# Eight cores, gated cross attention: context prepared inside the first pass, weight products between the passes

## Chip, cores and metric

One Trainium2 chip, all 8 cores run the same program, each with its own eighth of the 1024 tokens placed first. The metric is the device time of the slowest core in microseconds (us).

## The reference, cut to what matters

```
# x (1024,128); ctx (6404,128); layer 0: slot attention over the context, 3 iterations, then experts
Pn = rmsnorm(ctx, input_norm_w);  k = Pn @ Wk.T;  v = Pn @ Wv.T
slots = layernorm(x)                              # every one of the 1024 tokens is a slot
for _ in range(3):
    q = rmsnorm(slots, slot_norm_w) @ Wq.T
    attn = softmax(q @ k.T * SCALE, over the slots)
    attn = attn / (sum of attn over the context + EPS)
    slots = gru_cell(attn @ v, slots)
x = x + tanh(g0) * slots
x = x + tanh(g1) * experts(layernorm(x))          # 64 small experts
x = x + tanh(g2) * cross_attention(layernorm(x), layernorm(ctx))   # 16 heads of 64
x = x + tanh(g3) * experts(layernorm(x))          # 8 experts
```

The softmax is over the slots, so each core computes the first two iterations for all 1024 slots, and the third for its own 128. The cross attention needs `Wq_h @ Wk_h.T` and `Wv_h @ Wo_h` of each head, which depend on weights alone, and the layer-normed context in rows and transposed.

## The kernel before

The 6404 context rows are 51 tiles of 128 (`UT`), the last one partly filled. Slots lie transposed, 128 x 1024.

`prologue` (L210) is a block of its own. SP issues all loads in order: x (L275), the context in four chunks (L281), slot weights (L283), five small tensors (L285), four 512 KB weights of the cross attention (L288), the first experts' weights (L289, 4.2 MB). DVE takes mean and variance of every row (`stats`), ACT takes square roots with the Sqrt table, DVE takes reciprocals (`scales`), ACT and POOL scale the rows (L511, L306), PE transposes them in groups of four tiles (`turn`, L428), ACT writes the high fp16 part `pth` (L517), DVE the low part `ptl` (L384). Between the chunks stand the slots themselves (layer-normed x, transposed), the first queries (L466, L554, L410), the products of the slot weights (L450, L452) and those of the cross attention (`join`, L436, and their sum, L479). The block ends when all engines are through; only then does `slot_attention` start.

`slot_attention` (L568) runs three passes (`it`) over the 51 tiles. A step j of the first two passes is, per engine:

- PE: `values(j)`, 8 slot tiles times three products: exponentials' high part times high rows (L704), times low rows (L711), low exponentials times high rows (L718); then `scores(j + 3)`, six matmuls of 512 columns (L681 to L683) into two banks of PSUM, two pairs of banks in turn; then, at some steps, `turn_ln`, two transposes of a layer-normed context tile.
- DVE: `shift(j + 1)`, the maximum (L949) and its negative (L952); `scaled(j)`, the reciprocal of the sum (L960), a copy of a turned layer-norm tile (L978), the low rows `vl` (L971).
- ACT: exponentials with their sum (L831), high rows `vh` (L837), at some steps the high part of a layer-norm row (L823).
- POOL: low exponentials `el` (L925), at the same steps the low part of that row (L895, L899).

Buffers of exponentials, `vh` and `vl` are four deep (`R`). The layer-norm rows and turns fall on every second step of the first two passes (23 each) and every eighth of the third (5). The order on every engine is written out by hand; semaphores join the engines. Behind a pass stand the averages, the gates (L739) and ten matmuls on zeros that keep PE busy (`keep_awake`, L61), then squares, roots and queries of the next pass (L169, L173, L188), nine zeroing matmuls for the sums (L733) and the scores. In the third pass (`own`) the value work is a single tile, and each step does a gate product ahead of its values where one is due (L757).

Of the kernel before, what the change touches and what calls it, by code (L numbers as in the profile page):

```python
# [6 lines left out]
FP32 = mybir.dt.float32  # L7
# [79 lines left out]
def build(nc, a, out):  # L87
    with ExitStack() as stack:
# [29 lines left out]
        k.ld_x, k.ld_small, k.ld_slot_w, k.ld_w0, k.ld_join = (k.sem(f"ld_{n}") for n in ("x", "small", "slot_w", "w0", "join"))  # L118

        with ExitStack() as l0:  # L120
# [10 lines left out]
            with ExitStack() as pro:  # L131
                prologue(k, pro, a, q)
            with ExitStack() as at:
                slot_attention(k, at, q)
# [11 lines left out]
CHUNKS = [(0, 8), (8, 20), (20, 36), (36, UT)]  # L146
# [63 lines left out]
def prologue(k, scope, a, q):  # L210
# [3 lines left out]
    nc, ps = k.nc, k.ps  # L214
    w = k.slot_w
    wq, wk, wv = (w[:, D * n:D * n + D] for n in range(3))
    wih = w[:, 3 * D:6 * D]
    wqv_t = k.sb("slot_wqv_t", [P, 2 * D], FP32, scope)
    x_st = k.sb("n0_stats", [P, TT, 6], FP32, scope)
    x_mv = k.sb("n0_mv", [P, TT, 2], FP32, scope)  # L220
    x_sc = k.sb("n0_scale", [P, 2, TT], FP32, scope)
    x_rt = k.sb("n0_root", [P, 2, TT], FP32, scope)

    x_ms = k.sb("n0_mean_squares", [P, TT], FP32, scope)
    x_rs = k.sb("n0_rms_scale", [P, 3, TT], FP32, scope)
    st = k.sb("ctx_stats", [P, UT, 6], FP32, scope)
    mv = k.sb("ctx_mv", [P, UT, 2], FP32, scope)
    msq = k.sb("ctx_msq", [P, 2, UT], FP32, scope)
    root = k.sb("ctx_roots", [P, 2, UT], FP32, scope)
    recips = k.sb("ctx_root_recips", [P, 2, UT], FP32, scope)  # L230
    rms_v = k.sb("ctx_rms_v", [P, UT], FP32, scope)
    mask = k.sb("row_mask", [P, 1], FP32, scope)


    free = k.n_rows[:, :, :, :].rearrange("p t a d -> p (t a d)").bitcast(FP32)
    wq_t, wk_t, wv_t, wo, xn = (free[:, INNER * n:INNER * (n + 1)].rearrange("p (c d) -> p c d", d=D) for n in range(5))
    xr = free[:, 5 * INNER:5 * INNER + TT * D].rearrange("p (i d) -> p i d", d=D)
    wvo_sum = k.sb("wvo_sum", [P, D], FP32, scope)
    bias_b = wqv_t[:, 0:TO]
# [21 lines left out]
    def joined(which, r):  # L261

        return [(odd, slice(DH * odd, DH * odd + DH), JOIN[which][r] + odd) for odd in range(2)]

    def on_pool(j):

        return j % 5 in (1, 3)
# [1460 lines left out]
```

## Time and profile before

| | us |
|---|---|
| median of 3 runs (lowest, highest) | 845.82 (844.06, 846.95) |
| profiled execution, its time | 846.1 |
| its span, slowest of 8 cores (others from 837.5) | 844.4 |
| PE busy | 804.8 (95%) |
| DVE busy | 559.6 (66%) |
| POOL busy | 493.6 (58%) |
| ACT busy | 473.5 (56%) |
| DMA traffic | 18.37 MB |

Busy time is the time in which an engine had an instruction under way. Matmuls are pipelined and overlap, so PE's busy time is not its peak rate. Times in the rows below are on the slowest core, from its span's start.

### The profile page before, as it was taken

What the parts mean: (1) busy time and instruction counts of PE and PEld (TensorE: products, weight loads), DVE (VectorE), ACT (ScalarE), POOL (GpSimd) and SP (SyncE); (2) the same over time, 40 slices, a digit from 0 to 9 for tenths busy, and PEclk for the clock granted to TensorE, in tenths of its full rate; (3) what the DMA queues carried; (4) which work ended last, traced back from release to release, by engine and by line L of the source; (5) the groups of instructions that cost most, each with busy time, mean ns of one, the idle gap of its engine ahead of it and who ended that gap; (6) DMA issues with size and microseconds to landing.
All of it is one profiled execution on the core that took longest, in us unless ns stands there. A gap on an engine that the chain in (4) does not pass through costs nothing. (4 is left out here: it accounts for less than half of the span.)

```text
span 844.4 us, 16635 instructions; the slowest of 8 cores (837.5 to 844.4 us)
## 1 busy us (share of the span) xinstructions
PE 804.8 (95%) x6116; PEld 490.8 (58%) x6136; DVE 559.6 (66%) x1250; ACT 473.5 (56%) x959; POOL 493.6 (58%) x578
## 2 busy tenths in 40 slices
PE   3679999999999999999998999999999999999998
PEld 2557777775577777745444667555444444444458
DVE  6858888885788888769996487873665376511133
ACT  4656666666566666569997555335333433444441
POOL 3438888882688888528883036445444545555520
PEclk9899999999999999999999999999999999999999
DMA  8900000000000000000001600000000000000000
GB/s 211 295 16 2 2 1 2 2 2 2 1 2 2 2 2 2 2 1 2 1 2 38 262 1 2 1 1 1 1 1 1 0 1 1 1 1 0 1 1 4
DMA packets 11265, 18.37 MB, mean 22 GB/s; under 512 B 944, under 2 KB 10672, under 8 KB 10800
## 3 DMA queue, kind: packets, MB, share of 16 engines
q1 hardware_dynamic: 11184, 17.32, 6.7%
q8 instruction: 48, 0.79, 0.4%
q14 instruction: 33, 0.27, 0.1%
HBM read 17.25 MB, written 0.07 MB: 21 GB/s over the span
## 5 line engine op out<-in xcount | busy, mean ns | idle before, releaser
L1606 POOL TENSOR_TENSOR x_exps_lo<-x_exps 128x512 f16<-128x512 f32 (+2 forms) x204 | 171.0, 841 | 179.8 <-ACT x_exps L1590 140.1
L1590 ACT ACTIVATE x_exps<-ps 128x512 f32<-128x512 f32 (+2 forms) x255 | 130.0, 512 | 181.1 <-PE ps L1520 180.6
L925 POOL TENSOR_TENSOR slot_exps_lo<-slot_exps 128x1024 f16<-128x1024 f32 (+1 forms) x102 | 189.0, 1853 | 58.9 <-ACT slot_exps L831 58.9
L949 DVE TENSOR_REDUCE slot_mx<-ps 128x1 f32<-128x1024 f32 x153 | 185.9, 1215 | 13.6 <-PE ps L683 10.2
L831 ACT ACTIVATE slot_exps<-ps,slot_nb 128x1024 f32<-128x1024 f32 x153 | 168.4, 1100 | 10.9 <-DVE slot_nb L952 9.4
L1628 DVE TENSOR_REDUCE run_max<-ps 128x1 f32<-128x512 f32 (+1 forms) x208 | 130.2, 665 | 50.9 <-PE ps L1493 48.8
L837 ACT ACTIVATE slot_vh<-ctx_rows,slot_rec 128x129 f16<-128x129 f32 x153 | 61.3, 401 | 104.6 <-DVE slot_rec L960 104.6
L681 PE MATMUL ps<-slot_qh,ctx_rms_t_hi 128*128 128x512 f16 x302 | 114.6, 380 | 3.4 <-ACT slot_exps L831 3.1
L683 PE MATMUL ps<-slot_qh,ctx_rms_t_lo 128*128 128x512 f16 x302 | 114.5, 379 | 0.0
L682 PE MATMUL ps<-slot_ql,ctx_rms_t_hi 128*128 128x512 f16 x302 | 114.5, 379 | 0.0
L971 DVE SCALAR_TENSOR_TENSOR slot_vl<-ctx_rows,slot_rec,slot_vh 128x129 f16<-128x129 f32 x102 | 64.5, 632 | 39.3 <-ACT slot_vh L837 39.3
L1619 DVE TENSOR_TENSOR x_exps_lo<-x_exps 128x512 f16<-128x512 f32 (+1 forms) x51 | 33.2, 652 | 83.9 <-PE ps L1532 73.0
L1530 PE MATMUL ps<-x_exps,ctx_ln_rows 128*128 128x512 bf16 (+2 forms) x254 | 86.7, 341 | 1.2
L1520 PE MATMUL ps<-q_shifted_hi,ctx_ln_t 128*128 128x512 f16 (+2 forms) x255 | 85.7, 336 | 0.0
L1532 PE MATMUL ps<-x_exps_lo,ctx_ln_rows 128*128 128x512 f16 (+2 forms) x255 | 85.3, 334 | 0.3 <-POOL x_exps_lo L1606 0.2
L1519 PE MATMUL ps<-q_shifted_lo,ctx_ln_t 128*128 128x512 f16 (+2 forms) x255 | 85.5, 336 | 0.0
L1518 PE MATMUL ps<-q_shifted_hi,ctx_ln_t 128*128 128x512 f16 (+2 forms) x255 | 85.3, 335 | 0.1
L1529 PE MATMUL ps<-x_exps,ctx_ln_rows 128*128 128x512 bf16 (+2 forms) x236 | 80.1, 339 | 0.0
L711 PE MATMUL ps<-slot_vl,slot_exps 128*128 128x129 f16 x851 | 73.6, 221 | 1.1 <-DVE slot_vl L985 0.5
L704 PE MATMUL ps<-slot_vh,slot_exps 128*128 128x129 f16 x851 | 73.1, 221 | 0.1
L718 PE MATMUL ps<-slot_vh,slot_exps_lo 128*128 128x129 f16 x851 | 73.1, 221 | 0.0
L1493 PE MATMUL ps<-ctx_ln_t,q_hi 128*128 128x512 f16 (+1 forms) x208 | 69.3, 372 | 1.0 <-ACT q_hi L1569 0.5
(251 smaller groups left out, 1196.4 us busy)
## 6 DMA issues: line engine op xcount, KB each, us to landing
ffn_w<-in_ffn_w SPq DMA_DIRECT2D x1, 6144.0 KB, 21.1
ffn_w<-in_ffn_w SPq DMA_DIRECT2D x1, 4224.0 KB, 21.0
ctx_rows<-in_ctx SPq DMA_DIRECT2D x1, 1024.0 KB, 12.0
ctx_rows<-in_ctx SPq DMA_DIRECT2D x1, 896.0 KB, 10.6
ctx_rows<-in_ctx SPq DMA_DIRECT2D x1, 768.0 KB, 7.7
slot_w<-in_slot_w SPq DMA_DIRECT2D x1, 576.0 KB, 8.5
x_rows<-in_x SPq DMA_DIRECT2D x1, 512.0 KB, 6.1
ctx_rows<-in_ctx SPq DMA_DIRECT2D x1, 512.0 KB, 7.7
```

Of the source, the lines that this page charges most:

```text
L681: pe.matmul(o, k.pth[:, tile(j)], qh[:, half(h)], start=True, stop=False)
L682: pe.matmul(o, k.pth[:, tile(j)], ql[:, half(h)], start=False, stop=False)
L683: ins = pe.matmul(o, k.ptl[:, tile(j)], qh[:, half(h)], start=False, stop=True)
L831: act.activation(e[:, j % R, :].rearrange("p (h n) -> p h n", h=2), ps[:, b:b + 2, :], ACT.Exp, bias=nb[:, j % R, :], accum_out=sums[:, j ...
L925: pool.tensor_tensor(el[:, q, at], e[:, q, at], top(e[:, q, at]), ALU.subtract).then_inc(el_ready, 1)
L949: m_chain(dve.tensor_reduce(mx[:, q, :], ps[:, b:b + 2, :], AX.XY, ALU.max))
L1519: pe.matmul(o, k.n_t[:, j, 0, :], ql[:, b, w], start=False, stop=False)
L1520: pe.matmul(o, k.n_t[:, j, 1, :], qh[:, b, w], start=False, stop=True).then_inc(s_ready, 1)
L1530: pe.matmul(o, k.n_rows[:, j, 1, :], eh, start=False, stop=False)
L1590: act.activation(e[:, u % R, 0:w], ps[:, u % NSB, 0:w], ACT.Exp).then_inc(exp_done, 1)
L1606: pool.tensor_tensor(el[:, q, 0:w], e[:, q, 0:w], top(e[:, q, 0:w]), ALU.subtract).then_inc(pool_low, 1)
L1628: dve.tensor_reduce(runmax[:, h, g:g + 1], ps[:, bank(use), 0:keys], AX.X, ALU.max).then_inc(side_free, 1)
```

## The change

The block `prologue` is gone. Two classes take its work, and `slot_attention` calls them inside its own block.

`Opening` prepares slots, first queries, and context tiles 0 to 11 ahead of the first pass; the other tiles at set steps of that pass: statistics in `STATS`, squares on POOL, roots by Ln and Exp on ACT (one table for all), scales on POOL, scaled rows on ACT, turns of four tiles on PE through bank 7 in `TURNS`, high part two steps later, low part three steps later. The slots are transposed at steps 3 and 44, the input weight product is at step 46. The tokens of other cores are loaded in another order.

`Joins` has the products of the cross attention's weights. Their inputs are loaded into the second half of the first experts' weights (`FIRST` = 17 of 33 chunks), whose own load waits for the last product. Two rounds of products stand behind the gate of pass 1 and two behind that of pass 2.

Besides: in the first two passes the value products are in the order high rows, low exponentials, low rows (not in the last two steps). Layer-norm rows: 20 in the first pass (every second step from 10), 31 in the second, none in the third; turns: none, 43 (steps 5 to 47), 8. In the third pass the last values stand ahead of the last gate product, and there are fewer matmuls on zeros.

```diff
+class Joins:
+    def total(self, pe):
+        for c in range(INNER // P):
+            ins = pe.matmul(self.k.ps[:, self.SUM_BANK, 0:D], self.wv_t[:, c, :], self.wo[:, c, :], start=c == 0, stop=c == INNER // P - 1)
+        ins.then_inc(self.sum_ps, 1)
+    def product(self, pe, n):
+        which, r = self.ROUNDS[n]
+        lhs, rhs = (self.wv_t, self.wo) if which == "vo" else (self.wq_t, self.wk_t)
...
+        for s in range(INNER // P // 2):
+            c = r * (INNER // P // 2) + s
+            for odd, bank in enumerate(self.BANKS[n]):
+                at = slice(DH * odd, DH * odd + DH)
+                ins = pe.matmul(self.k.ps[:, bank, tile(s)], lhs[at, c, :], rhs[at, c, :], start=True, stop=True)
...
-CHUNKS = [(0, 8), (8, 20), (20, 36), (36, UT)]
+CHUNKS = [(0, 8), (8, 12), (12, 20), (20, 36), (36, UT)]
...
+class Opening:
+    HEAD = {0: 2, 1: 7}
+    TURNS = {0: 2, 5: 3, **{9 + 4 * n: 4 + n for n in range(G - 4)}}
+    SLOTS = {3: 0, 44: 1}
+    STATS = {**{n: (14 + 3 * n, min(17 + 3 * n, 36)) for n in range(8)}, **{8 + n: (36 + n, 37 + n) for n in range(UT - 36)}}
+    SQUARES, ROOTS, SCALES = {1: 2, 7: 3, 22: 4}, {2: 2, 8: 3, 23: 4}, {2: 2, 8: 3, 23: 4}
+    LN_SCALES = {1: 0, 3: 1, 5: 2, 10: 3, 25: 4}
...
+        sp.dma_start(k.x[:, 0, :], a["x"][0:P, :]).then_inc(k.ld_x, 16)
+        sp.dma_start(k.x[:, 1:TT, :], a["x"][P:T, :].rearrange("(p i) d -> p i d", i=TT - 1)).then_inc(k.ld_x, 16)
...
+    def gpsimd(self, pool):
...
+        pool.wait_ge(self.xr_scaled, 1)
+        for i in range(1, TT, 2):
+            pool.tensor_scalar(self.xr[:, i, :], k.x[:, i, :], self.x_rs[:, 1, i:i + 1], self.x_rs[:, 2, i:i + 1],
+                               ALU.mult, ALU.add).then_inc(self.xr_pool, 1)
+        pool.wait_ge(self.scaled, 1)
+        self.rows_beside(pool, 0)
+        self.squares_beside(pool, 1)
+        self.slot_rows(pool, range(0, 2))
+        self.scales(pool, chain, 1)
+        pool.wait_ge(self.scaled, 2)
+        self.rows_beside(pool, 1)
+        self.slot_rows(pool, range(2, TT))
...
+    def squares_beside(self, pool, c):
...
+        pool.wait_ge(self.aggr_done, hi)
+        pool.tensor_scalar(msq[:, 1, lo:hi], mv[:, lo:hi, 1], 1e-5, None, ALU.add)
+        self.pool_chain(pool.tensor_tensor(msq[:, 0, lo:hi], mv[:, lo:hi, 0], mv[:, lo:hi, 0], ALU.mult))
+        self.pool_chain(pool.tensor_tensor(msq[:, 0, lo:hi], msq[:, 0, lo:hi], mv[:, lo:hi, 1], ALU.add))
+        pool.tensor_scalar(msq[:, 0, lo:hi], msq[:, 0, lo:hi], 1e-6, None, ALU.add).then_inc(self.msq_ready, 1)
...
+    def vector_gap(self, dve, j):
+        if j == 0:
+            self.low(dve, 1)
+        elif j - 3 in self.TURNS:
+            self.low(dve, self.TURNS[j - 3])
+        if j in self.STATS:
...
+            self.stats(dve, lo, hi)
...
+    def roots(self, act, c):
...
+        self.act_chain(act.activation(self.lg[:, :, lo:hi], self.msq[:, :, lo:hi], ACT.Ln))
+        act.activation(self.recips[:, :, lo:hi], self.lg[:, :, lo:hi], ACT.Exp, scale=-0.5)
+        act.activation(self.root[:, lo:hi], self.lg[:, 0, lo:hi], ACT.Exp, scale=0.5).then_inc(self.roots_done, 1)
...
 def slot_attention(k, scope, sq, a):
...
+                    pe.wait_ge(joins.copied[2 * it - 2], 2)
+                    if it == 1:
+                        joins.total(pe)
+                    else:
+                        keep_awake(k, pe, Joins.SUM_BANK, AWAKE)
...
+                    if not own and j < UT - 2:
+                        pe.wait_ge(el_ready, n0 + j + 1)
+                        for i in tiles(it):
+                            pe.matmul(acc[i], el[:, q, tile(i)], vh[:, q, :], start=False, stop=False, skip_group_check=True)
+                        pe.wait_ge(vl_ready, n0 + j + 1)
+                        for i in tiles(it):
+                            ins = pe.matmul(acc[i], top(e[:, q, tile(i)]), vl[:, q, :], start=False, stop=False, skip_group_check=True)
+                        ins.then_inc(pv_done, 1)
+                        return
...
-                        if j >= 1:
+                        if j == UT:
+                            values(j - 1)
+                            early_gates(j - 1)
+                        elif j >= 1:
                             early_gates(j - 1)
                             values(j - 1)
...
-                        if j >= UT - AWAKE_LAST:
+                        if j >= UT - 3 and j != UT - 1:
...
-                keep_awake(k, pe, GZ, AWAKE_OWN if own else AWAKE_GATES)
+                if own:
+                    keep_awake(k, pe, GZ, AWAKE_OWN)
+                else:
+                    keep_awake(k, pe, GZ, 3)
+                    pe.wait_ge(nz_ready, gates_before(it) + 1)
+                    joins.product(pe, 2 * it)
+                    pe.wait_ge(rh_ready, gates_before(it) + 2)
+                    joins.product(pe, 2 * it + 1)
...
                         exps(j)
+                        if not it:
+                            opening.scalar_gap(act, j)
                         rows_high(j)
-                        ln_high(ln_tile(it, j))
+                        if not it:
+                            opening.scalar_step(act, j)
+                        ln_high(ln_row(it, j))
```

In `slot_attention`, the opening's `gpsimd_step` follows POOL's low exponentials of a step, and `vector_gap` stands on DVE between the reciprocal and the low rows. Ahead of the first step PE has 24, 5, 4 and 3 matmuls on zeros in the opening.

## Rows read from the trace of the kernel before

**Rows 1.** Page, part 1: busy us, share of span, instructions.

```profile
PE 804.8 (95%) x6116; PEld 490.8 (58%) x6136; DVE 559.6 (66%) x1250; ACT 473.5 (56%) x959; POOL 493.6 (58%) x578
```

**Rows 2.** Busy time by stage, columns: stretch, length, engines, PE clock, DMA, GB/s.

```profile
0.00:51.70 51.70, 26.98 (x159) 20.79 (x160) 32.87 (x191) 32.07 (x79) 16.38 (x37) 0.90 0.77 213
51.70:193.00 141.30, 139.64 (x1553) 101.36 (x1554) 113.23 (x228) 85.41 (x177) 117.08 (x97) 1.00 0.01 2
...
213.00:353.00 140.00, 138.35 (x1540) 100.31 (x1539) 113.29 (x230) 85.07 (x177) 116.38 (x97) 1.00 0.01 2
...
374.00:452.00 78.00, 77.32 (x462) 38.19 (x462) 75.41 (x175) 73.81 (x157) 62.49 (x131) 1.00 0.00 1
```

**Rows 3.** Timeline, opening: start, us, engine, line, operation, tiles, count.

```profile
6.91 1.64 DVE L325 BATCH_NORM_STATS2 n_stats<-x_rows 128x6 f32<-128x128 f32 x8 [5.51 <-DMA x_rows<-in_x]
...
9.96 3.19 ACT L495 ACTIVATE ctx_ln_rows<-x_rows,n_scale 128x128 f32<-128x128 f32 x8 [0.47 <-DVE n_scale L331]
...
26.52 1.88 PE L466 MATMUL ps<-slot_exps,slot_wqk 128*128 128x512 f32 x4
...
52.35 0.38 PE L681 MATMUL ps<-slot_qh,ctx_rms_t_hi 128*128 128x512 f16 x1
```

**Rows 4.** By line, min/median/max ns; then two rows of the timeline.

```profile
L311 POOL TENSOR_SCALAR ctx_ln_rows<-x_rows,n_rms_scale x8: 442/445/461, 16.1 to 19.1; 128x128 f32<-128x128 f32 x8
...
L384 DVE SCALAR_TENSOR_TENSOR ctx_rms_t_lo<-ps,ctx_rms_t_hi x13: 545/680/691, 25.2 to 48.7; 128x512 f16<-128x512 f32 x12, 128x384 f16<-128x384 f32 x1
...
L306 POOL TENSOR_SCALAR ctx_rows<-ctx_rows,ctx_rms_v x20: 598/604/627, 14.3 to 41.2; 128x128 f32<-128x128 f32 x20
...
39.49 2.24 PE L436 MATMUL ps<-ctx_ln_rows 64*128 64x128 f32 x32
...
41.66 1.86 PE L428 MATMUL ps<-ident,ctx_rows 128*128 128x128 f32 x15
```

**Rows 5.** Timeline of two steps of the first pass.

```profile
120.79 0.22 PE L727 MATMUL ps<-ident_h,ctx_ln_rows 128*128 128x128 f16 x1
...
120.91 0.62 PE L704 MATMUL ps<-slot_vh,slot_exps 128*128 128x129 f16 x8
...
124.70 1.89 POOL L925 TENSOR_TENSOR slot_exps_lo<-slot_exps 128x1024 f16<-128x1024 f32 x1 [0.26 <-ACT slot_exps L831]
...
125.82 0.92 DVE L971 SCALAR_TENSOR_TENSOR slot_vl<-ctx_rows,slot_rec,slot_vh 128x129 f16<-128x129 f32 x1 [0.54 <-ACT slot_vh L837]
...
126.35 0.62 PE L704 MATMUL ps<-slot_vh,slot_exps 128*128 128x129 f16 x8
...
126.80 0.63 PE L711 MATMUL ps<-slot_vl,slot_exps 128*128 128x129 f16 x8
```

**Rows 6.** By line, first pass: count, busy us, mean ns, idle before.

```profile
L895 POOL TENSOR_SCALAR ctx_ln_f<-ctx_rows,ctx_ln_r,ctx_ln_m 128x128 f32<-128x128 f32 x23 | 13.2, 574 | 0.0
...
L899 POOL TENSOR_TENSOR ctx_ln_rows<-ctx_ln_f,ctx_ln_rows 128x128 f16<-128x128 f32 x23 | 9.9, 428 | 1.9
...
L978 DVE TENSOR_SCALAR ctx_ln_t<-ps 128x256 f16<-128x256 f32 x23 | 9.3, 405 | 0.0
```

**Rows 7.** Timeline between the first two passes.

```profile
205.02 2.32 PE L61 MATMUL ps<-zero_h 128*128 128x512 f16 x10
...
207.18 1.02 PE L169 MATMUL ps<-slots_t,slot_wqk 128*128 128x512 f32 x2
...
211.02 2.11 PE L733 MATMUL ps<-zero_h 128*128 128x512 f16 x9
```

**Rows 8.** Timeline of the third pass's end.

```profile
454.18 0.70 DVE L985 SCALAR_TENSOR_TENSOR slot_vl<-ctx_rows,slot_rec,slot_vh 128x129 f16<-128x129 f32 x2 [0.20 <-ACT slot_vh L837]
...
454.79 0.81 PE L61 MATMUL ps<-zero_h 128*128 128x512 f16 x3
...
455.44 0.38 PE L739 MATMUL ps<-slots_t,slot_w 128*128 128x128 f32 x2
```

**Rows 9.** Busy time of 5 us of the opening, columns as in rows 2.

```profile
35.00:40.00 5.00, 5.00 (x30) 4.45 (x30) 2.44 (x11) 3.46 (x7) 1.74 (x3) 0.51 1.01 324
```

More of the change, by code:

```diff
@@ L571, in slot_attention @@
+def slot_attention(k, scope, sq, a):
     nc, ps, slots = k.nc, k.ps, k.slots
@@ L664, in scores @@
                         pe.wait_ge(exp_done, n0 + j - held + 1)
+                    if not it and j % GT == 0:
+                        pe.wait_ge(opening.low_done, j // GT + 1)
                     if j == 0 and it:
@@ L751, in _ @@
                     scores(j)
+                    if not it and j == 0:
+                        opening.turn(pe, 1)
+                if not it:
+                    pe.wait_ge(opening.xr_copied, 2)
+                    pe.wait_ge(opening.w_copied, 1)
+                else:
+                    pe.wait_ge(joins.copied[2 * it - 1], 2)
+                zero_sums()
+                if it == 1:
+                    joins.const(pe)
                 if own:
@@ L772, in _ @@
                             scores(j + LEAD)
-                        turn_ln(ln_tile(it, j - 2))
+                        if not it and (j in opening.TURNS or j in opening.SLOTS or j == opening.WVI_STEP or ln_turn(it, j) is not None):
+                            opening.bank_free(pe, j)
+                            if sum(step < j for step in LN_STEPS[0]):
+                                pe.wait_ge(nt_done, sum(step < j for step in LN_STEPS[0]))
+                            opening.tensor_step(pe, j)
+                        turn_ln(ln_turn(it, j))
                 if not own:
                     pe.wait_ge(nt_done, sum(LN_COUNT[:it + 1]))
+                    pe.wait_ge(opening.w_copied, 2)
                     gate(GH, 2, 1, True, True, True)
@@ L805, in _ @@
         def _(act):
+            opening.scalar(act)
             for it in range(NITER):
@@ L812, in _ @@
                     sq.highs(act, it)
+                    for odd in range(2):
+                        joins.act_copy(act, 2 * it - 1, odd)
                 def turned_ln(n):
@@ L886, in _ @@
         def _(pool):
+            opening.gpsimd(pool)
             for it in range(NITER):
@@ L925, in _ @@
                     pool.tensor_tensor(el[:, q, at], e[:, q, at], top(e[:, q, at]), ALU.subtract).then_inc(el_ready, 1)
-                    ln_low(ln_tile(it, j))
+                    if not it:
+                        opening.gpsimd_step(pool, j)
+                    ln_low(ln_row(it, j))
                 for h, at in enumerate(halves(it)):
```

727 lines of the change are left out of this document (403 added, 324 removed).

## The prediction

> **What bounds the kernel now.** I read the page's busy times first [rows 1]: TensorE (PE) is busy in 95% of the span, no other engine in more than 66%. Then the busy time by stage [rows 2]. It splits the kernel into the opening (0 to 51.7 us), the first and second pass of slot attention (141.3 and 140.0 us with PE busy in nearly all of it), the third, shorter pass and what follows, which the diff hardly touches. In the opening PE is busy for 27 of 51.7 us, DVE for 32.9, ACT for 32.1, POOL for 16.4: nobody is full, it is a chain over engines and loads. The first score matmul stands at 52.35 us [rows 3].
>
> Then one pair of steps of the first pass [rows 5]. The value matmuls of one step start at 120.91, those two steps later at 126.35: 5.44 us for two steps, with one turned layer-norm row (120.79 to 120.91, 0.12 us). So a plain step is (5.44 - 0.12) / 2 = 2.66 us of PE issue, and PE waits for nothing: the two long passes are bound by PE, and work put into them costs what it costs PE, as long as the other engines keep up. Of those POOL is the fullest, 117 of 141 us [rows 2].
>
> **A. The opening.** The new kernel prepares only what the first steps need: slots, the query weights, tiles 0 to 3, then 4 to 11; the other tiles and all weight products of the cross attention leave. The chain, by rows of before:
> - The statistics of x start at 6.91 (its load was issued at 0.80). The new load has seven eighths of x in runs of 3.5 KB instead of 0.5 KB; bounds 4.5 and 6.9, I take 6.0. From there to the scaled rows is 3.05 us in before (6.91 to 9.96) [rows 3]; ahead of the second scaling stand two small ACT operations in place of one twice, statistics of four tiles (0.28 us each, by the eight of x: 1.64 us and their aggregation) and two small DVE operations: 11.1 us.
> - Eight tiles of x, shared by ACT (0.40 each, [rows 3]) and POOL (0.445, [rows 4]), with the query weight's copy between: 13.1. Transposes of the second half: 13.6. Meanwhile DVE does four more tiles' statistics and the squares; two copies from PSUM of 0.65 with the scales of chunk 0 between: 14.9.
> - Rows 0 to 3, two on ACT and two on POOL (0.604 each [rows 4]) from 14.2: 15.5. Four transposes, then the second query product (1.88 for two, 0.94 each [rows 3]): 17.0. High and low parts of tiles 0 to 3 (0.68 at most each [rows 4]) and of the queries run beside it and end about 17.6 to 18.5.
>
> The first score thus starts about 18.0 instead of 52.35: -34.3 us. From both sides: 16 (x landed at 4.5, nothing waits for the five small loads, issued behind the first context load) and 22 (small loads at 12.3 and every hand-over 0.1 later than I count).
>
> **B. What the first pass takes over on PE.** Tiles 4 to 50 are 47 transposes, the slots 8 more. Fifteen of them took 1.86 us, 0.124 each [rows 4]: 55 x 0.124 = 6.8. The input weight product of 384 columns is under the 0.94 of 512: 0.7. The 23 turned layer-norm rows leave: -23 x 0.12 = -2.8 [rows 5]. Sum +4.7 us.
>
> **C. The first steps are not PE's.** POOL enters the pass late: behind four context rows, squares, two slot rows, scales, two more context rows and six slot rows (6 x 0.445) it starts its first low exponentials at about 23.5, where the exponentials end at 22.4: +1.1. In steps 0 to 7 DVE has three tiles of statistics a step: 1.21 maximum, 0.3 of small ones, 0.95 statistics, 0.36 low rows is 2.8, against 2.66. Low rows can't run beside POOL's low exponentials: POOL's ran from 124.70 to 126.59, DVE's low rows from 125.82 to 126.74, 0.92 us instead of 0.36, ended 0.15 behind POOL [rows 5]. POOL has 1.89 plus about 1 us of squares, scales and layer-norm scales in steps 1, 3, 5 and 7. No row of before shows these small POOL operations; the bounds are 0.1 and the 0.445 of a whole tile, I take 0.2. Together about 0.35 a step over eight steps, 2.9. Sum +4.0 us; bounds 0 (all of it hidden by the three steps of lead) and 12 (half a microsecond in each of the 23 steps that have statistics).
> The Trainium skill, "SBUF — State Buffer", section "SBUF: two separate sides", says that the port pair that VectorE and GpSimd share is an exclusive lock, held for a whole instruction. The trace agrees (0.92 us and the end 0.15 us behind POOL's, above); by that rule the low rows and POOL's work add up instead of overlapping, which is the first rival below; without it C is its lower bound, and the time 820.
>
> **D. Between the passes.** The weight products stand behind the gate, in place of seven of the ten idle-time matmuls that run from 205.02 to the slots' products at 207.18, 0.216 each [rows 7]. Two rounds of eight took 2.24 us, 1.12 each [rows 4]. Gate ended 205.02, three idle ones 0.65, two rounds 2.24, a start delayed by 0.1: about 208.0 instead of 207.18. The roots' chain behind it moves by about 0.7. The sum of eight products (0.22 each by the own-gate matmul [rows 8], 1.8 us) takes the place of nine zeroing matmuls (from 211.02, 9 x 0.216 = 1.9 [rows 7]), which come back as three behind the first scores, 0.65, plus one product; the start of a pass has some idle PE, so 0.4 of this shows. DVE's and ACT's copies of the products (two of about 0.65) lie in waits of theirs for the roots and the first maximum. 1.1 us a gap, two gaps: +2.2; bounds 0.5 and 5.
>
> **E. Second pass.** 43 turned rows for 23: +20 x 0.12 = +2.4. DVE copies one each step (0.405 [rows 6]): 20 x 0.4 = 8 us more on its 113 of 140, and mostly in its wait for ACT's high rows. POOL gets 31 layer-norm rows for 23, 1.0 us each [rows 6]: 51 x 1.89 + 31 = 127 of 140 us. It fits; bounds 2.4 and 10.
> The new order, low exponentials ahead of low rows, wants the former 0.45 earlier, by the eight matmuls from 126.35 to 126.80 [rows 5]: at 126.80. They were done at 126.59, 0.21 before. The low rows, which ended at 126.74, get until 127.25. I cost this at nothing, both signs open by 1 us.
>
> **Waits that are added.** POOL waits in steps 1, 7 and 22 for DVE's aggregated statistics; behind that wait its next low exponentials are queued, and PE waits for those: this is in C. ACT waits in steps 2, 8 and 23 for POOL's squares, with the next exponentials behind it; it has 1.6 us of work in a step of 2.66 (85 of 141 us [rows 2]), so a wait under 1 us is covered, and costs its length beyond that. PE waits for each group's low part (one step of room by the table of steps) and for the copied products behind the scores. SP waits for the products before it loads the rest of the first feed-forward weights; nothing else is queued behind it until the third pass has ended.
>
> **F. Third pass and end.** ACT loses five high rows and gets three turned rows more: -0.3. The last values move ahead of a gate product (0.22) and of three idle matmuls (454.79 to 455.44) [rows 8]; their low rows are ready at 454.88: -0.7. Sum -1.0. The first feed-forward weights' second half is loaded during the third pass (2 MB, and the load of 4.2 MB landed in 21 us) long before its use: 0.
>
> **Sum.** -34.3 + 4.7 + 4.0 + 2.2 + 2.4 - 1.0 = -22.0 us. The profiled execution took 846.1 us with a span of 844.4, 0.3 above the median of 845.8, so I forecast from it: **824 us**.
>
> **Rivals.**
> 1. *DVE and POOL hold the whole first half of the first pass.* For: the lock above, three statistics a step, POOL at 83% before anything is added. Against: the other half of POOL's old load (23 layer-norm rows) falls to 20. If POOL's 1.89, the low rows' 0.36, the 0.15 between them and 0.7 of added small work simply follow each other, a step is 3.1, 0.44 over PE's 2.66; in the 23 steps with statistics that is 10 us in place of C's 4: 830 us.
> 2. *The opening's chain is longer.* PE works in short pieces there; in before the granted clock was 0.51, the 1.2 GHz level, between 35 and 40 us, behind a stretch of waits [rows 9]. At that level the first scores take twice their 0.216, 2.5 us over five; with small loads landing at 12.3 the first score comes at 22: 830 us. The Trainium skill, "TensorE: Matmul & The Clock Gate", section "What's actually happening", says that an idle PE drops to half rate and needs sustained work to come back; the row agrees, and the new opening has 36 idle-time matmuls against it.
> 3. *The starved steps are hidden.* The lead of three steps swallows C, and x lands at 4.5: 818 us.
> 4. *Slower.* Low exponentials first makes PE wait for POOL in every step with a layer-norm row: 1.89 + 1.0 + the lock's 0.36 = 3.25 against 2.66, and if the debt isn't paid back in the steps between, 51 rows cost 0.6 each, 31 us: -22 + 31 gives 855. It decides from 0.22 us a step over 102 steps. Against it: before, PE showed no wait with the same POOL work, and the spare 0.21 is re-made after one wait, as POOL and ACT then stand earlier against PE.
> 5. *The gain isn't there*, as the first steps wait for the last tiles' load or for all scales: 846. The diff has a wait by chunk for each, so hardly.
>
> **Chances.** Forecast 0.56 (its own range 819 to 829), rival 1 0.17, rival 2 0.12, rival 3 0.09, rival 4 0.04, rival 5 0.02. About 0.3% is what a measurement of this kernel can tell from no change. Faster 0.94, within it 0.02, slower 0.04. The range 816 to 834 takes in rivals 1 to 3.
>
> **What would show it.** In the timeline of after: the first score at 16 to 22; the exponentials' spacing in steps 0 to 8 over 2.9 us (C) or near 2.7 (rival 3), and from step 24 at 2.66 plus transposes; in the second pass 2.78 a step with no wait of PE for low exponentials (rival 4 has them in each row step); the first score behind the gate about 1 us later than the 20 us between the passes of before; last values some 0.7 us nearer to the last exponentials. The forecast fails if PE waits for POOL through the passes or if the opening ends behind 22.

## The result and the profile after

The changed kernel's profiled execution took 820.82 us, its span is 819.1 us (core 4, the slowest). Before, these were 846.1 and 844.4. In part of the executions of either kernel TensorE's granted clock is 0.81 for some 150 us behind 440 us, which adds 20 to 25 us (on one chip the changed kernel took 845.0 to 845.7 in all of ten executions with it, the kernel before 843.3 to 845.3 in the three of nineteen without it); the times above, and their ratio of 0.9707 (95% interval 0.969 to 0.9725), are of executions without it. The forecast was 824 (own range 819 to 829): the sign and the size came out as said, 3 us too high.

The first part of the page after, against [rows 1], shows TensorE (PE) at 98% instead of 95%. Its busy time fell by 3 us only. What went away is mostly time in which PE stood idle.

```profile
PE 801.6 (98%) x6147; PEld 487.1 (59%) x6147; DVE 560.7 (68%) x1214; ACT 474.0 (58%) x976; POOL 492.9 (60%) x616
```

I cut both spans at the same instructions, read from the timelines of the two slowest cores: the first score matmul, the first gate product behind the last values of a pass, the first score of the next pass, the slots' last transpose.

| stretch | before | after | difference | forecast |
|---|---|---|---|---|
| span's start to first score | 52.35 | 18.10 | -34.25 | A -34.3 |
| first pass, to the gate product | 144.18 | 150.68 | +6.50 | B + C +8.7 |
| gap to the second pass's first score | 16.43 | 16.55 | +0.12 | D, half: +1.1 |
| second pass, to the gate product | 144.17 | 147.69 | +3.52 | E +2.4 |
| gap to the third pass's first score | 16.44 | 16.91 | +0.47 | D, half: +1.1 |
| third pass, to the last transpose | 86.70 | 85.01 | -1.69 | F -1.0 |
| rest | 384.13 | 384.16 | +0.03 | 0 |
| sum | 844.4 | 819.1 | -25.3 | -22.0 |

The opening after, from the timeline (start, us, engine, line, operation; it answers to [rows 3]):

```profile
7.51 1.65 DVE L439 BATCH_NORM_STATS2 n_stats<-x_rows 128x6 f32<-128x128 f32 x8 [6.03 <-DMA x_rows<-in_x]
...
12.12 1.76 POOL L382 TENSOR_SCALAR ctx_ln_rows<-x_rows,n_rms_scale 128x128 f32<-128x128 f32 x4 [9.93 <-DVE n_rms_scale L453]
...
14.02 0.63 PE L562 MATMUL ps<-ident,ctx_ln_rows 128*128 128x128 f32 x4 [0.26 <-ACT ctx_ln_rows L619]
14.70 1.10 PE L566 MATMUL ps<-slot_exps,slot_wqk 128*128 128x512 f32 x2
...
14.79 1.42 POOL L397 TENSOR_SCALAR ctx_rows<-ctx_rows,ctx_rms_v 128x128 f32<-128x128 f32 x4 [0.91 <-DVE ctx_rms_v L498]
...
17.36 0.68 DVE L527 SCALAR_TENSOR_TENSOR ctx_rms_t_lo<-ps,ctx_rms_t_hi 128x512 f16<-128x512 f32 x1
...
18.10 0.39 PE L819 MATMUL ps<-slot_qh,ctx_rms_t_hi 128*128 128x512 f16 x1 [0.30 <-DVE ctx_rms_t_lo L527]
```

The chain is the one that the forecast walked, but it starts 1.5 us later (7.51 against 6.0) and takes 10.6 us instead of 12.0.

A point that one core hides: before, the eight cores took 837.5 to 844.4 us and had their first score at 45.3 to 52.4; after, 817.4 to 819.1 and 16.4 to 18.1. In before, a weight load landed late on the slowest core and the matmuls behind it ran at half rate. These rows are core 1's (span 837.5), then core 2's:

```profile
29.83 1.16 PE L436 MATMUL ps<-ctx_ln_rows 64*128 64x128 f32 x16 [2.64 <-DMA ctx_ln_rows<-in_wq_t]
30.92 1.97 PE L428 MATMUL ps<-ident,ctx_rows 128*128 128x128 f32 x16
```

```profile
33.88 2.08 PE L436 MATMUL ps<-ctx_ln_rows 64*128 64x128 f32 x16 [5.48 <-DMA ctx_ln_rows<-in_wq_t]
35.89 3.67 PE L428 MATMUL ps<-ident,ctx_rows 128*128 128x128 f32 x16
```

The same sixteen transposes take 1.97 us on the one and 3.67 on the other, whose granted clock is 0.51 there [rows 9]. So about 20 us of the gain are there between the fastest cores too (837.5 and 817.4), and the other 5 or so exist because the metric is the slowest core and the new opening has no such wait.

The first pass after, its largest waits of PE (engine, tile and line, released by, us in all, times, longest):

```profile
PE ps L846 <- POOL slot_exps_lo L1113: 1.5, 4, 0.5
PE ps L819 <- ACT slot_exps L1015: 1.0, 1, 1.0
PE ps L819 <- DVE ctx_rms_t_lo L527: 0.3, 1, 0.3
```

The third of these lies ahead of the first score, in the opening. Before had 1.4 for the exponentials at the start and 0.2 for low rows. And a step with four transposes (0.43 us from the first to the values behind them), one that waits for POOL, and one whose wait is too short for the view:

```profile
52.81 0.60 PE L578 MATMUL ps<-ident,ctx_rows 128*128 128x128 f32 x4
53.24 0.62 PE L842 MATMUL ps<-slot_vh,slot_exps 128*128 128x129 f16 x8
...
55.90 0.62 PE L842 MATMUL ps<-slot_vh,slot_exps 128*128 128x129 f16 x8
56.81 0.63 PE L846 MATMUL ps<-slot_vh,slot_exps_lo 128*128 128x129 f16 x8 [0.29 <-POOL slot_exps_lo L1113]
...
107.68 0.62 PE L842 MATMUL ps<-slot_vh,slot_exps 128*128 128x129 f16 x8
108.30 0.63 PE L846 MATMUL ps<-slot_vh,slot_exps_lo 128*128 128x129 f16 x8
```

Eight such matmuls go out in 0.46 us, so the second group could start 0.46 behind the first. At 56.81 it starts 0.91 behind, at 108.30 it starts 0.62 behind, and this 0.16 stands in no row of waits. Read so, from start to start, PE's value matmuls were held up by 2.75 us in nine steps of the first pass after, where the view lists 1.5 in four, and by 0.53 in two steps before. The waits of the experiments below are given as the view lists them, and this sum beside them where it says more.

Since the steps are so regular, I took the starts of the first value matmul of each step as a clock. From the first to the last of them (50 in the trace): first pass 134.16 us before, 140.00 after; second pass 134.14 before, 136.35 after. Before, they stand 2.77 and 2.67 apart in turn (a step with a turned row, one without); after, 2.66 in plain steps and 3.10 with four transposes in the first pass, 2.77 in the second from its seventh step on.

### The profile page after: what moved, and what is told of

Its sections match the earlier page's. It is cut to its first block and busy times, and to the rows that moved or that the text cites. A ratio compares the mean times of both kernels' runs of the same rounds, so it can differ in the third digit from the quotient of the medians.

```text
span 819.1 us, 16781 instructions; the slowest of 8 cores (817.4 to 819.1 us)
## 1 busy us (share of the span) xinstructions
PE 801.6 (98%) x6147; PEld 487.1 (59%) x6147; DVE 560.7 (68%) x1214; ACT 474.0 (58%) x976; POOL 492.9 (60%) x616
## 5 line engine op out<-in xcount | busy, mean ns | idle before, releaser
L1732 PE MATMUL ps<-x_exps,ctx_ln_rows 128*128 128x512 bf16 (+2 forms) x255 | 87.5, 343 | 0.0
L1733 PE MATMUL ps<-x_exps,ctx_ln_rows 128*128 128x512 bf16 (+2 forms) x255 | 87.1, 341 | 0.0
L1172 DVE SCALAR_TENSOR_TENSOR slot_vl<-ctx_rows,slot_rec,slot_vh 128x129 f16<-128x129 f32 x102 | 67.7, 664 | 24.9 <-ACT slot_vh L1021 23.2
L842 PEld LDWEIGHTS ps<-slot_vh,slot_exps 128*128 128x128 bf16 x851 | 56.8, 98 | 17.6 <-issue 1.4
L846 PE MATMUL ps<-slot_vh,slot_exps_lo 128*128 128x129 f16 x784 | 60.8, 221 | 1.6 <-POOL slot_exps_lo L1113 1.5
```

The costliest lines, as they stand in the source:

```text
L842: pe.matmul(acc[i], top(e[:, q, tile(i)]), vh[:, q, :], start=False, stop=False, skip_group_check=True)
L1732: pe.matmul(o, k.n_rows[:, j, 0, :], eh, start=j == 0, stop=False)
L1733: pe.matmul(o, k.n_rows[:, j, 1, :], eh, start=False, stop=False)
```

## The experiments

Whole times can't be compared here, as most runs have the stretch at 0.81 that the section on the result names, behind all stages that the change touches. So I compare stages: P1 is first score to first score of the second pass, P2 from there to the third pass's first score, P3 from there to the slots' last transpose (P2 and P3 meet at the last start among that first score's high-row matmuls, 350.6 in after). Their clock is 1.00, and they repeat within 0.2 us from core to core, but for the two experiments with a range. Each row is read from one execution, on its eight cores.

| kernel | first score, cores | P1 | P2 | P3 |
|---|---|---|---|---|
| before | 45.3 to 52.4 | 160.6 | 161.0 | 86.3 |
| after | 16.4 to 18.1 | 167.2 | 165.2 | 84.4 |
| 1 old value order | 16.3 to 17.3 | 168.1 | 165.4 | 84.4 |
| 2 late start | 19.2 to 22.0 | 167.1 to 169.9 | 165.2 | 84.3 |
| 3 narrow statistics | 16.2 to 17.7 | 166.8 | 165.2 | 84.4 |
| 4 few products | 16.5 to 17.7 | 166.6 | 164.9 | 84.4 |
| 5 control | 16.0 to 17.6 | 167.2 | 165.2 | 84.4 |
| 6 zeroing earlier | 16.4 to 17.6 | 167.2 | 164.5 | 84.4 |
| 7 short runs of x | 17.0 to 19.9 | 167.2 | 165.2 | 84.4 |
| 8 no idle matmuls | 17.6 to 19.0 | 167.2 to 168.2 | 165.2 | 84.4 |
| 9 old end | 16.6 to 17.7 | 167.2 | 165.2 | 85.0 |
| 10 turned twice | 16.3 to 17.6 | 170.8 | 165.3 | 84.4 |
| 11 rows in the second pass | 16.3 to 17.7 | 165.4 | 168.0 | 84.4 |
| 12 turns in the third pass | 16.3 to 17.6 | 167.2 | 163.8 | 112.0 |

**Control.**

> The changed kernel as it stands, beside the next three on one chip, so that stages of equal clock can be compared. Theory: opening 16.3 to 18.1 us to the first score matmul, first pass (first score to the first score of the second pass) 166.8 to 167.3 us, second to third 165.3, third to the slots' last transpose 84.3, rest 384.2 at full clock. Rival (the earlier run was a lucky one): stages differ from these by more than 0.5 us at full clock.

The stages are those of the first run within 0.1 us. The granted clock behind them, on its core 2 (stretch, length, busy time and instructions of PE, PEld, DVE, ACT, POOL, PE's clock, DMA share, GB/s):

```profile
500.00:550.00 50.00, 50.00 (x283) 27.89 (x281) 31.24 (x53) 18.02 (x42) 22.31 (x32) 0.81 0.00 1
```

**1. The value order undone** (question: is low exponentials first worth something, or nothing as E says?).

```diff
-                    if not own and j < UT - 2:
-                        ... high rows, low exponentials, low rows; return
```

> The changed kernel with the value products of the first two passes in the old order (high rows, low rows, low exponentials). Theory (the order costs or gives nothing, as PE waits only 1.5 us in the first pass of after): within 1 us of after, 820 to 822, with POOL's waits of PE (four of 0.3 to 0.5) gone and some for the low rows in their place. Rival (the new order is what lets PE run on in steps full of small POOL and DVE work, as the low rows end behind POOL's low exponentials): slower by 3 us or more, in the first pass. Other rival (the new order is what makes PE wait): faster by about 1.5 us.

P1 grew by 0.85 us, P2 by 0.15. In the first pass PE now waits for DVE's low rows instead:

```profile
PE ps L849 <- DVE slot_vl L1163: 2.0, 5, 0.5
```

So the new order takes the first pass from 2.0 us of waits in five places to 1.5 in four; from start to start the hold-ups fall from 3.60 to 2.75, which is all of the 0.85. In the second pass it is nearly free. It was costed at 0 with a margin of 1 us, which holds.

**2. PE waits for all context loads** (question: do late loads hold the first steps?).

```diff
+                if not it:
+                    pe.wait_ge(k.ld_ctx[len(CHUNKS) - 1], 32)
```

> The changed kernel, with PE waiting ahead of the first scores until all context tiles have landed (about 24 to 28 us by the issue at 17.4 and the landing of before). Theory (the gain of the opening is the start of the first score, one to one): first score at 24 to 28, the span longer than after's 819.1 by that shift less what POOL, DVE and ACT get done meanwhile, so 5 to 9 us more, 825 to 828. Rival (the first pass after an early start is starved of prepared tiles, so that a later start is made good): under 3 us more.

The loads had landed earlier than I expected, so the first scores came at 19.2 to 22.0 us and not at 24 to 28. P1 didn't shrink by more than 0.1 us on any core: loads don't hold the steps, and a later start is not made good. On core 0, whose wait was 2.49 us, P1 was 167.1. On the others it grew, by 2.7 us on core 1. Core 1's timeline, and its busy time with the clock in the last but two columns:

```profile
21.35 0.61 PE L819 MATMUL ps<-slot_qh,ctx_rms_t_hi 128*128 128x512 f16 x1 [4.38 <-DMA ctx_rows<-in_ctx]
21.75 0.63 PE L820 MATMUL ps<-slot_ql,ctx_rms_t_hi 128*128 128x512 f16 x1
...
27.41 0.38 PE L820 MATMUL ps<-slot_ql,ctx_rms_t_hi 128*128 128x512 f16 x1
```

```profile
22.00:24.00 2.00, 2.00 (x6) 0.80 (x5) 0.00 (x0) 0.00 (x0) 0.00 (x0) 0.50 0.99 257
```

Behind an idle time of 4.38 us matmuls come 0.43 us apart, the 1.2 GHz level, until 27 us, then 0.22. Twelve scores and four transposes took 5.8 us, on core 0 3.0. Core 1's first values stand 1.85 us further behind its first score than core 0's, as a part of the slow matmuls falls into the wait for the exponentials; the next three steps, with a wait of 0.86 us for POOL, add 0.94. This is the forecast's second rival, made on purpose: a late load can cost its wait and up to 2.7 us on top. The new opening leaves PE no such wait: P1 of after is the same within 0.1 us on all eight cores.

**3. Statistics over 16 of the 128 columns from tile 14 on.**

```diff
-            dve.bn_stats(self.st[:, j, :], self.k.rows[:, j, 0:D])
+            dve.bn_stats(self.st[:, j, :], self.k.rows[:, j, 0:D if j < 14 else 16])
```

> The changed kernel, with the statistics inside the first pass taken over 16 of the 128 columns (from tile 14 on), which leaves part of the computation out. DVE gets back about 0.12 us a tile, 0.35 a step in steps 0 to 7. Theory (the starved steps are POOL's squares and scales and the low exponentials behind them, not DVE's statistics): less than 0.5 us faster. Rival (DVE's three tiles of statistics a step set the pace of the first eight steps): 1.5 to 3 us faster.

P1 lost 0.4 us of the 6.6 that it had grown by: one of the four waits for POOL went (1.2 us in 3). The reading of the rows for the statistics is not what holds the steps; DVE's other new work, the sums behind the statistics and the low parts, is still there.

**4. Two of eight products in each round, one of eight of the sum;** the others are left out.

```diff
-        for c in range(INNER // P):
+        for c in range(1):
...
-        for s in range(INNER // P // 2):
+        for s in range(1):
```

> The changed kernel with two of each eight weight products between the passes, and one of the eight of the sum: most of the cross attention's weight products are left out. Theory (the products take the place of idle-time matmuls, and behind the gate 12 products of 0.14 us are on the path to the mean squares, 0.62 us of wait for them in after): 1.0 to 1.6 us faster over both gaps. Rival (they lie wholly in the wait for the table load, the square and the roots): no change, under 0.3 us. Other rival (their copies on DVE and ACT delay the start too, which this leaves in): gap times shrink but the scores do not start earlier.

P1 lost 0.65 and P2 0.35 us, less than the 1.0 to 1.6 that I expected of both, though some 6 of every 8 products are gone (two rounds took 2.06 us, the sum 1.95, in after). Where the sum stood, the first score now waits:

```profile
183.05 0.39 PE L807 MATMUL ps<-slot_qh,ctx_rms_t_hi 128*128 128x512 f16 x1 [0.99 <-ACT slot_qh L277]
```

So the sum lies in a wait for the queries' high part that is there anyway, and the rounds cost their part beyond the idle-time matmuls that they replaced.

**6. Zeroing (and the constant's product) ahead of the third scores.**

```diff
                 for j in range(LEAD):
+                    if j == LEAD - 1:
+                        ... wait for the copies; zero_sums(); joins.const(pe) in pass 2
                     scores(j)
```

> The three zeroing matmuls (and the constant's product in the second pass) stand ahead of the third scores instead of behind them. Theory (D): behind the third scores they lie on the path from the exponentials to the first values, about 0.65 us in the first pass and 0.8 in the second, and ahead of them they fill PE's wait: stages of 166.6 instead of 167.2 and 164.9 instead of 165.3 us, 1.0 us of the whole. Rival 1: PE's queue is what bounds the start, each stage is as before within 0.1 us. Rival 2: the third scores come late and hold up the exponentials of step 2, each stage 0.3 us longer.

P2 lost 0.7 us, P1 nothing. In the second pass the matmuls moved into PE's wait for the first exponentials. In the first they did too (1.0 fell to 0.4), but what was won there was waited for again behind it: the waits for POOL went from 1.5 in 4 places to 1.9 in 5, and the hold-ups from start to start from 2.75 to 3.45.

**7. x in runs of 0.5 KB.**

```diff
-        ... a["x"][P:T, :].rearrange("(p i) d -> p i d", i=TT - 1)
+        ... a["x"][P:T, :].rearrange("(i p) d -> p i d", p=P)
```

> Seven eighths of x are loaded in runs of 0.5 KB as before the change, which permutes the slots' rows against the output. Theory (A): the long runs landed later, so the statistics of x start at about 6.9 instead of 7.5 us and the first score 0.5 us earlier than in the control. Rival 1: the landing is set by other traffic, within 0.1 us of the control. Rival 2: my forecast's step, long runs land sooner: statistics 0.9 us later than in the control.

My theory fell. In this kernel the long runs are the earlier ones. Over the eight cores the statistics of x start at 5.5 to 9.3 us (median 7.3), in the control at 5.4 to 7.0 (median 6.2). I had built the theory on core 4 of the profiled execution, whose 7.5 is simply the latest of eight (5.6 to 7.5, median 6.6). Against the kernel before the long runs won nothing, though: there, with runs of 0.5 KB and another order of loads, the eight cores started at 4.9 to 7.3 (median 5.8). What sets the landing is not separated. Everywhere the first score follows these statistics by 10.5 to 11.5 us.

**8. No idle-time matmuls in the opening.**

```diff
-        keep_awake(k, pe, self.Q_BANK, 24)
...
-        keep_awake(k, pe, self.XR_BANK, 3)
```

> The 36 matmuls on zeros of the opening are left out. Theory: PE is granted its full clock from the first score on all the same only if it was kept busy, so without them the opening's transposes and query products and the first scores run at the 1.2 GHz level: the query products take twice as long (about 1 us more) and the first five scores 2.5 us more, first pass 168 to 170 us instead of 167.2, and the granted clock of the first 20 us under 0.7. Rival: the clock is 1.0 in the opening without them too; first score and stages within 0.2 us of the control.

The theory was right on the opening: the first score follows the statistics by 11.7 to 11.9 us instead of 10.6. On core 2:

```profile
11.43 1.98 PE L559 MATMUL ps<-ident,ctx_ln_rows 128*128 128x128 f32 x8 [1.67 <-POOL ctx_ln_rows L382]
13.39 2.05 PE L563 MATMUL ps<-slot_exps,slot_wqk 128*128 128x512 f32 x2
...
17.74 0.39 PE L815 MATMUL ps<-slot_qh,ctx_rms_t_hi 128*128 128x512 f16 x1 [0.63 <-DVE ctx_rms_t_lo L527]
```

The query product takes 2.05 us where after has 1.10. By the first score the rate is full, so my 2.5 us for the scores didn't come; P1 grew by up to 1.0 us on some cores, where the second scores wait 0.6 to 0.8 us for DVE's low part of the queries. I had expected the granted clock under 0.7 there; the profile's column says 1.00 for all of it, beside matmuls that take twice as long:

```profile
11.00:14.00 3.00, 2.58 (x9) 1.94 (x10) 2.50 (x12) 2.39 (x9) 1.75 (x5) 1.00 0.93 258
```

The Trainium skill, "TensorE: Matmul & The Clock Gate", section "What's actually happening", says that the throttled rate is the default and activity lifts it. The durations agree (2.05 against 1.10 us).

**9. The old end of the third pass.**

```diff
-                        if j == UT:
-                            values(j - 1)
-                            early_gates(j - 1)
-                        elif j >= 1:
+                        if j >= 1:
...
-                            keep_awake(k, pe, ln_bank(it), 3 if j < UT else AWAKE_LAST)
+                            keep_awake(k, pe, ln_bank(it), 1 if j + LEAD < UT else 3 if j < UT else 5)
```

> The end of the third pass as before: last values behind the last gate product, and one matmul on zeros more in each of the last steps (1, 3 and 5 instead of 3 and 4). Theory (F): the last values come 0.7 us later, so the third pass, from its first score to the slots' last transpose, takes 85.0 to 85.2 instead of 84.4 us, all other stages as they are. Rival: the values were not on the chain of the end, 84.4; what the pass gained (2.0 us instead of 1.0) then comes from ScalarE's high rows alone.

P3 is 85.0 instead of 84.4: the end is worth 0.6 to 0.7 us, as F says. In after the last values directly follow those of the step before (compare [rows 8]):

```profile
430.04 0.22 PE L865 MATMUL ps<-slot_vh,slot_exps_lo 128*128 128x129 f16 x1
430.10 0.22 PE L842 MATMUL ps<-slot_vh,slot_exps 128*128 128x129 f16 x1
```

**10. Every transpose of a context tile twice.**

```diff
         for s, j in enumerate(ts):
-            ins = pe.transpose(...)
+            for again in range(2):
+                ins = pe.transpose(...)
```

> Each transpose of a context tile is done twice, 4 more in the opening and 47 more in the first pass; results unchanged. Theory (B): the pass is TensorE's nearly everywhere, so 47 x 0.11 = 5.1 us are added to its 167.2, less at most 1 us that falls into the waits of the first steps: 171.3 to 172.4. Rival 1: transposes fall into waits of PE for the other engines: below 170. Rival 2 (each step with a group of transposes makes ScalarE and POOL late as well): over 173.

P1 grew by 3.6 us, to 170.8: less than the 4.1 to 5.2 of my theory, and not rival 1 either, which had it below 170. The 47 transposes are 5.1 us of issue at 0.108; PE's waits in the pass fell at the same time, those for POOL from 1.5 us in four places to 0.2 in one, the one for the exponentials from 1.0 to 0.6. Issue less vanished waits, 5.1 - 1.7 = 3.4, is what was measured within 0.2. PE's added work and POOL's lateness are not simply a sum: the one pays for the other in part.

**11. All layer-norm rows in the second pass.**

```diff
-    LN_EARLY = 20
+    LN_EARLY = 0
```

> All 51 layer-norm rows are made in the second pass, one a step, instead of 20 and 31. Theory: POOL then needs 1.89 + 0.9 us in every step against 2.78 of PE, and 0.15 more for the lock with DVE's low rows, so PE waits for low exponentials and the second pass (first score to first score) takes 168 to 173 us instead of 165.3; in the first pass the waits at 57, 91 and 100 us (1.1 us) go, 166.1 instead of 167.2. Rival 1 (the forecast's rival 4 in full): 51 steps at 3.25 us, 185 us or more. Rival 2: POOL is no limit even then, 165.3; and the first pass's waits come from the small scale operations, 167.2.

P1 165.4 (-1.8), P2 168.0 (+2.7). In the first pass PE's waits for POOL fell from 1.5 to 0.3 us, and the hold-ups from start to start from 2.75 to 0.97, which is the whole 1.8: the layer-norm rows beside the new small operations were what made POOL late. In the second pass POOL never rests:

```profile
300.71 1.89 POOL L1113 TENSOR_TENSOR slot_exps_lo<-slot_exps 128x1024 f16<-128x1024 f32 x1
302.58 0.49 POOL L1084 TENSOR_SCALAR ctx_ln_f<-ctx_rows,ctx_ln_r,ctx_ln_m 128x128 f32<-128x128 f32 x1
303.15 0.43 POOL L1088 TENSOR_TENSOR ctx_ln_rows<-ctx_ln_f,ctx_ln_rows 128x128 f16<-128x128 f32 x1
303.54 1.89 POOL L1113 TENSOR_TENSOR slot_exps_lo<-slot_exps 128x1024 f16<-128x1024 f32 x1
```

From one low exponential to the next 2.83 us, and PE's steps are 2.83 apart too instead of 2.77, though the view of waits gives PE none: the 0.06 a step fall under what it lists. They stand ahead of the low exponentials' products, as at 108.30 above, and sum to 2.77 us over the pass, in after to 0.47. This is rival 4, slower by POOL, at its true price: a step of POOL's is 2.83 and not 3.25, as DVE's low rows fall in with it.

**12. Half of the second pass's turned rows in the third.**

```diff
-    LN_STEPS = ([], [s for s in range(5, 48)])
+    LN_STEPS = ([], [s for s in range(5, 48, 2)])
...
-                {3 + 5 * n: ...
+                {3 + n: ...
```

> The second pass turns 22 layer-norm rows (every second step from 5) instead of 43, the third 29 instead of 8. Theory (E): a turned row costs PE's issue, 0.12 us each, so the second pass loses 21 x 0.12 = 2.5 us, 162.7 to 162.9 instead of 165.3, and the third gains at most as much, 84.4 to 87. Rival 1: rows cost nothing, since PE has slack with low exponentials first, and the 4.3 us that the second pass grew by lie between the passes: 165.3. Rival 2: DVE's copies of rows (0.4 us) are what costs: the second pass loses 4 us or more.

P2 lost 1.4 us, not 2.5; P3 grew by 27.6, not by 2.6. In the second pass the plain steps are 2.65 to 2.72 and those with a turned row 2.79 or, about every fifth of them, 2.95: with less to do, PE is held up ahead of the low exponentials, which POOL makes, by 1.36 us in all, in after by 0.47. Rows at 0.108 are 2.3 us less, hold-ups 0.9 more: 1.4. In the third pass a turned row waits for ScalarE's copy of the one before, which comes three steps later in its order, so one a step can't work:

```profile
PE ps L876 <- ACT ctx_ln_t L1001: 22.2, 14, 1.8
```

That was a fault of my experiment, not foreseen, and says nothing about the change.

**A better version?** Experiment 6 keeps the whole change and is 0.7 us shorter in the second pass. The median of its ten executions was 844.77 us where the control's was 845.36 on the same chip: 0.07%, which goes the same way as the stage but is less than the whole times here can be trusted for. Experiment 11 shows that fewer layer-norm rows in the first pass win more there (1.8 us for 20 rows) than they cost while POOL has room in the second; a number between 0 and 20 may be worth 1 us and wasn't tried.

## Why the forecast came out, step by step

**A, opening: -34.25, forecast -34.3. Right in its sum by two misses of 1.4 to 1.5 us that cancel: luck.** x landed at 7.5, not 6.0: the time is that of the latest core, and the latest x was usable at 6.7 to 7.5 in every run of the new kernel with the long runs, so a value near the middle of the cores was the wrong one to take. The chain behind it took 10.6, not 12.0. The tail was over-costed: POOL's rows took 0.37 us each (four in 1.42) where [rows 4] had 0.604, and the small loads were there in time. Experiment 8 shows that the 36 idle matmuls hold 1.1 to 1.3 us of it. What I didn't read was the spread over cores of before: 5 us of this step are the slowest core's own late load. Counted from the other cores' first scores, 45.3 to 50.4 us, the step would have been 27 to 32.

**B and C, first pass: +6.5, forecast +8.7. This step failed, as a term of the sum that was too large.** B in issue: 55 transposes at 0.108 (four in 0.43) are 5.9, not 6.8; the input weight product 0.64; 23 turned rows less at 0.10 (2.77 against 2.67) -2.3, not -2.8: +4.2, forecast 4.7. C is the rest of the 6.5, 2.3 instead of 4.0. From start to start the hold-ups of the value products grew from 0.53 to 2.75, the wait for the exponentials shrank by 0.44, and the zeroing put 0.65 ahead of the first values, which the forecast has nowhere for this pass: 2.4.

C had all of its 4.0 in the first eight steps. There only about 0.6 came: one step of 3.19 for 2.66, with the wait at 31 us in it, while steps 1, 4, 6, 7 and 8 took 2.66 or 2.67 like any plain step.

```profile
22.56 3.80 POOL L1113 TENSOR_TENSOR slot_exps_lo<-slot_exps 128x1024 f16<-128x1024 f32 x2
...
27.13 1.23 DVE L1146 TENSOR_REDUCE slot_mx<-ps 128x1 f32<-128x1024 f32 x1
...
29.07 1.89 POOL L1113 TENSOR_TENSOR slot_exps_lo<-slot_exps 128x1024 f16<-128x1024 f32 x1
...
29.33 1.78 DVE L1172 SCALAR_TENSOR_TENSOR slot_vl<-ctx_rows,slot_rec,slot_vh 128x129 f16<-128x129 f32 x1
...
31.04 1.21 DVE L1146 TENSOR_REDUCE slot_mx<-ps 128x1 f32<-128x1024 f32 x1
...
34.06 1.22 DVE L1146 TENSOR_REDUCE slot_mx<-ps 128x1 f32<-128x1024 f32 x1
...
36.52 1.22 DVE L1146 TENSOR_REDUCE slot_mx<-ps 128x1 f32<-128x1024 f32 x1
```

Two of its terms were mis-sized. POOL started its first low exponentials at 22.56, not 23.5, and PE never waited for them. And a step of DVE's with three tiles of statistics, from one maximum to the next, took 2.46 (34.06 to 36.52) where nothing lengthened it, under PE's 2.66, and I had summed 2.8; the other unlocked ones took 2.60 to 3.02, with low rows of up to 0.69 us or a low part of 0.67 in some of them. Once DVE and POOL shut each other out as [rows 5] showed: the low row at 29.33 took 1.78 us beside POOL's 1.89 and ended 0.15 behind them, and that step of DVE's took 3.91 (27.13 to 31.04). The lead of three steps took in most of it, and the steps with transposes, 3.1 us of PE, gave DVE and POOL time to catch up (experiment 10 shows how they pay for each other). POOL's small operations took 0.19 to 0.31 us each, near the 0.2 that I took.

What did come, I had not costed: the other three waits, at 57, 91 and 100 us, hold-ups of 0.45 to 0.65 us each from start to start. They stand where layer-norm rows meet squares and scales, and experiment 11 removes them.

**D, gaps: +0.12 and +0.47, forecast 1.1 each; too large for the gaps, too small for the pass's start.** These rows are after's gate end and first root, then before's first root, whose gate ended at 205.02 [rows 7]:

```profile
177.28 0.81 PE L61 MATMUL ps<-zero_h 128*128 128x512 f16 x3
...
182.03 0.69 ACT L263 ACTIVATE slot_exps<-ps,eps_1e 128x512 f32<-128x512 f32 x1 [0.62 <-PE ps L248]
```

```profile
209.23 0.69 ACT L188 ACTIVATE slot_exps<-ps,eps_1e 128x512 f32<-128x512 f32 x1
```

The first root starts 4.75 us behind the gate's end (the start of the idle matmuls behind it) instead of 4.21: the roots' chain did move, by 0.54 where I had 0.7, and in experiment 4 it is back at 4.21. But in this gap of before the first score had stood 0.6 us behind the ready queries, as it queued behind nine zeroing matmuls; after, it stands 0.2 behind them. So most of the shift fell into slack that I hadn't read. The zeroing and the constant's product behind the scores cost more than the 0.4: in the second pass the first values stand 6.83 us behind the first score instead of 5.53, of which 0.3 came back in the next step, and experiment 6 takes 0.7 of it away. Both together are 1.6 to 1.9 us, against 2.2.

**E, second pass: +3.5, forecast 2.4.** From first to last values it is +2.21, 20 steps at 0.10 to 0.11 us: the term was right. The other 1.3 stands ahead of the first values and is D's. The value order was worth 0.15 here and 0.85 in the first pass, inside the 1 us left open. Rival 4 didn't come, as POOL has idle time in its plain steps; with a row in every step it does (experiment 11).

**F, third pass: -1.7, forecast -1.0.** The last values are the 0.6 to 0.7 (experiment 9). The remaining 1.0 lies in the steps: those with a layer-norm row took 1.69 before, those with a turned row alone take 1.58 after, and a plain one 1.47. I had 0.3 for it. No run separates ScalarE's high rows from POOL's part.

**Rivals.** 1 (DVE and POOL hold the first half) would have given 830; most of what C expected of the first eight steps didn't come. 2 (half clock) is real as a mechanism, 2.7 us behind a wait of 4.4, but the wait isn't there. 3 (hidden, 818) is as near in number as the forecast: the first steps were hidden as it says, but x was not early, and the waits of later steps were in neither.

## What to carry to other kernels

Work that is moved out of a chain of waits into a stage that one engine fills costs that engine's issue time, here 4.2 us for 34 won (29 without the one late load), and 2.3 more, mostly for the others' lateness. When a step gets work on several engines, compare each engine's new period with the fullest one's, and look for steps where two kinds of added work meet: here they cost, and the crowded first steps didn't. Read the first instruction behind a landing on all cores before a step that hangs on it is priced: the metric is the slowest, so take the latest.

## What the runs showed of the hardware that I had not expected

- Without idle-time matmuls the profile gives a granted clock of 1.00 while two 512-column f32 products take 2.05 us instead of 1.10 (experiment 8); behind a wait of 4.38 us it gives 0.50 for the same slowness (experiment 2). Durations tell it in both cases, the column in one.
- x in runs of 3.5 KB was usable at 5.4 to 7.0 us over the control's cores, in runs of 0.5 KB at 5.5 to 9.3; in the kernel before, with 0.5 KB and another order of loads, at 4.9 to 7.3.
- A saturated POOL showed as 0.06 us more between PE's steps, 2.7 us in all, in no row of waits (experiment 11). The distance of two groups' starts shows it.
- A row of 128x128 f32 scaled by POOL took 0.37 us in the new opening and 0.604 in the old one [rows 4]. I didn't test why.
